# Second layer of a transformer on 8 cores: attention values normalised transposed, residual through TensorE, four expert score buffers, last root by logarithm

**Profile.** One profiled execution on the slowest core, in us unless ns is written; L12 is line 12 of the kernel. 1 busy time (PEld: TensorE's weight loads), 2 busy tenths in 40 slices (PEclk: granted clock), 3 DMA queues, 4 the chain that ended last, 5 costly groups with the idle time before them and its releaser, 6 DMA issues. The chain is left out here.

```text
span 254.0 us, 4905 instructions; the slowest of 8 cores (248.9 to 254.0 us)
## 1 busy us (share of the span) xinstructions
PE 226.1 (89%) x1784; PEld 186.2 (73%) x1784; DVE 158.5 (62%) x509; ACT 124.2 (49%) x247; POOL 44.9 (18%) x67
## 2 busy tenths in 40 slices
PE   5897899999999978879999999999888988787991
PEld 5873477667757645567999999999677668666991
DVE  5389999999887574856262536365696333535225
ACT  3391057657678563157682247371703752325750
POOL 3792520000435040015003000000000034001000
PEclk9998589999999995776999999999977999999998
DMA  6964750000020053000030022645300000000000
GB/s 139 270 171 99 218 182 0 3 1 3 3 83 1 3 182 87 0 3 0 4 103 4 10 72 95 169 112 135 73 3 0 0 3 0 3 0 5 0 0 10
DMA packets 7391, 14.28 MB, mean 56 GB/s; under 512 B 883, under 2 KB 1736, under 8 KB 7368
## 3 DMA queue, kind: packets, MB, share of 16 engines
q1 hardware_dynamic: 7368, 13.97, 20.0%
HBM read 12.86 MB, written 0.07 MB: 51 GB/s over the span
## 5 line engine op out<-in xcount | busy, mean ns | idle before, releaser
L571 ACT ACTIVATE P<-ps_sc 128x1024 f32<-128x1024 f32 (+2 forms) x46 | 43.5, 985 | 44.4 <-PE ps_sc L775 32.2
L1030 DVE TENSOR_REDUCE m_raw<-ps_ring 128x1 f32<-128x512 f32 (+1 forms) x96 | 53.0, 595 | 7.3 <-PE ps_ring L713 4.0
L581 ACT ACTIVATE P<-ps_sc,cols 128x256 f32<-128x256 f32 (+1 forms) x96 | 33.8, 444 | 23.2 <-PE ps_sc L880 18.5
L893 PE MATMUL ps_ring<-w,P 128*128 128x128 f32 x320 | 38.3, 275 | 0.0
L893 PEld LDWEIGHTS ps_ring<-w,P 128*128 128x128 f32 x320 | 36.9, 192 | 0.3
L703 PE MATMUL ps_ring<-k_m,q 128*128 128x512 f32 x64 | 27.1, 499 | 1.8 <-DMA k_m<-k_st 0.5
L1174 DVE SCALAR_TENSOR_TENSOR x<-ps_ring,comb,x 128x128 f32<-128x128 f32 x39 | 12.2, 347 | 23.8 <-PE ps_ring L893 23.8
L528 ACT ACTIVATE hi_part<-ps_ring,cols 128x256 fp32r<-128x256 f32 (+2 forms) x40 | 17.5, 524 | 10.4 <-PE ps_ring L663 9.3
L775 PE MATMUL ps_sc<-q,k_m 128*128 128x256 f32 x128 | 21.2, 294 | 0.5 <-DVE q L1065 0.5
L775 PEld LDWEIGHTS ps_sc<-q,k_m 128*128 128x128 f32 x128 | 19.2, 197 | 3.2 <-DVE q L1065 1.1
L805 PE MATMUL ps_of<-P,v_aug 128*32 128x256 f32 (+1 forms) x384 | 21.2, 348 | 0.0
(11 more groups left out here) (163 smaller groups left out, 387.2 us busy)
## 6 DMA issues: line engine op xcount, KB each, us to landing
w<-in_w SPq DMA_DIRECT2D x24, 256.0 KB, 3.6
watt<-in_watt SPq DMA_DIRECT2D x4, 512.0 KB, 5.0
w_raw<-in_w SPq DMA_DIRECT2D x8, 256.0 KB, 3.5
k_m<-k_st SPq DMA_DIRECT2D x8, 128.0 KB, 2.4
rows<-in_rows SPq DMA_DIRECT2D x1, 896.0 KB, 9.6
watt<-in_watt SPq DMA_DIRECT2D x4, 128.0 KB, 5.2
w_raw<-in_mask SPq DMA_DIRECT2D x2, 256.0 KB, 9.5
x<-in_x SPq DMA_DIRECT2D x1, 256.0 KB, 3.4
```

The costliest lines, as they stand in the source:

```text
L571: act.activation(P[t % PRING][0:p, :, 0:w], ps_sc[t % 2][0:p, :, 0:w], ACT.Exp, scale=float(HD) ** -0.5, **hidden_keys).then_inc(wide_done, 1)
L581: ins = act.activation(dst, src, ACT.Gelu, bias=col(COL_B1 + (L * E + e) * NC + c))
L893: ins = pe.matmul(bank[:, i * 128:(i + 1) * 128], hidden(P[t % PRING], L, c)[:, i * 128:(i + 1) * 128], w, start=c == 0, stop=c == NC - 1)
L1030: dve.tensor_reduce(raw[:, t, g, j:j + 1], bank[:, 0:S if a == 0 else S // HALVES], AX.X, ALU.max).then_inc(bank_done, 1)
```

**Old kernel.**

| | before |
|---|---|
| device time, 3 runs | 254.43, 256.65, 268.63 us; median 256.65 us |
| profiled execution | 256.07 us; span of the slowest core 254.0 us |
| busy, share of the span | TensorE 89%, VectorE 62%, ScalarE 49%, GpSimd 18% |
| second self-attention from its last exponentials to its normalisation | 204 to 212 us |
| attention to the context, to its normalisation | 212 to 230 us |
| expert stage | 231 to 249 us |
| last normalisation and store | 249 to 254 us |
| granted TensorE clock from 207 to 248.8 us | 1.00 |
| chain that ended last, largest line | L893 (second product of the experts) 3% of the span |

**Computes.**

```python
x = layernorm(x + attn(x, x, x, ..., causal=True), ln1_g, ln1_b)
x = layernorm(x + attn(x, ctx, ctx, ..., causal=False), ln2_g, ln2_b)
x = layernorm(x + moe(x, ...), ln3_g, ln3_b)

# attn: 16 heads of 8 columns, all float32
a = softmax(scores); o = einsum('bhqk,bkhd->bqhd', a, V); return o @ wo + bo
# moe: 8 experts, 128 -> 512 -> 128
h = gelu(x @ w1[e] + b1[e]); out = sum over e of combine[:, e] * (h @ w2[e] + b2[e])
# layernorm: (x - mean) / sqrt(var + 1e-5) * g + b
```

**Patch.**

- In the second layer each half of the values stays as it lies, columns by tokens. A product with a 0/1 matrix (W_SUM) gives the sum of its head to each row; VectorE takes the reciprocal of that 128x128 tile and multiplies the values by it. The output weights are laid out by the same rows, with zeros at unused ones, so the output projection is two products, one for each half.
- The residual enters the same PSUM bank as a product with the identity. The two normalisations read their input from that bank.
- The hidden layer of an expert takes one bank; in the second layer two experts share a ps_sc buffer, so four are in flight. The order of the steps at the end of the expert stage changes a little.
- The last normalisation takes its root as the others of its layer do: exp(-0.5 ln(v)) on ScalarE, with a table load, and one Newton step in place of three from an integer guess.

The diff, cut:

```diff
@@ -26,8 +26,9 @@
 BIG = 1e30
 R = 32
 HR = 3 * HD
-WATT = 2 * NG * 128 + 2 * 128
+WATT = 2 * NG * 128 + 4 * 128
 W_K, W_Q, W_V, W_O = 0, NG * 128, 2 * NG * 128, 2 * NG * 128 + 128
+W_SUM = W_O + 2 * 128
 COL_BQ, COL_BQ_LO, COL_BK, COL_BK_LO = 0, 4 * NG, 8 * NG, 12 * NG
 COL_LO_Q, COL_LO_K = 16 * NG, 16 * NG + 1
@@ -43,7 +44,7 @@
 ROW_BV, ROW_BO, ROW_LN = 0, 4, 8
 NROW = 14
 ROOT_GUESS, NEWTON = 0x5F3759DF, 3
-BY_LOG = [("sa",), ("ctx",), ("ln1",), ("ln2",)]
+BY_LOG = [("sa",), ("ctx",), ("ln1",), ("ln2",), ("ln3",)]
 EXP_TABLES, GELU_TABLES = "natural_log_exp_and_others", "gelu_and_others"
 PRING = 6
 RAW = 2
@@ -52,6 +53,9 @@
 WARM_UP = 20
+OF_NORM = {("ln1",): ("oproj", 2, 0), ("ln2",): ("oproj", 3, 0)}
 def is_self(a):
@@ -138,12 +142,12 @@
     max 2 0 1; max 2 0 0; max 2 0 1; mcols 2 0 0; wload; max 2 0 1 *2; mt 2 0 0; max 2 0 1 *3; wload; unit 2 0 0;
     max 2 0 1 *3; unit 2 0 0; max 2 0 1 *2; mcols 2 0 1; vproj 2; unit 2 0 0; wload; mt 2 0 1; unit 2 0 0; av 2 0 0;
     unit 2 0 1 *2; wload; av 2 0 0; oev 2 0 0; unit 2 0 1 *2; ckproj 1; av 2 0 1 *2; wload *2; oev 2 0 1; otr 2 0 1;
-    cvproj 1; otr 2 0 0; fill 4; aturn 2 0; fill 3; oproj 2 0; norma ln1; normb ln1; normc ln1; resid 3 0; fill 20;
-    turn ln1; fill 4; qproj 3 0 0; fill 10; max 3 0 0 *2; mcols 3 0 0; fill 7; mt 3 0 0; qproj 3 0 1; unit 3 0 0 *2;
-    fill 4; max 3 0 1 *2; mcols 3 0 1; av 3 0 0; oev 3 0 0; fill 2; mt 3 0 1; fill 3; unit 3 0 1 *2; fill 5;
-    av 3 0 1; oev 3 0 1; otr 3 0 0; otr 3 0 1; fill 4; aturn 3 0; fill 3; oproj 3 0; norma ln2; normb ln2; normc ln2;
-    resid 4 0; fill 20; turn ln2; fill 4; route 1 0; rsoft 1 0; fc1 1 0 *2; rgate 1 0; fc1 1 0 *2; fc2 1 0 *2;
-    fc1 1 0 *2; fc2 1 0; fc1 1 0; gturn 1 0; fc2 1 0 *2; gbias 1 0; fc1 1 0; fc2 1 0 *3; norma ln3; normb ln3; final
+    cvproj 1; otr 2 0 0; fill 4; fill 3; oproj 2 0; norma ln1; normb ln1; normc ln1; resid 3 0; fill 20; turn ln1;
+    fill 4; qproj 3 0 0; fill 10; max 3 0 0 *2; mcols 3 0 0; fill 7; mt 3 0 0; qproj 3 0 1; unit 3 0 0 *2; fill 4;
+    max 3 0 1 *2; mcols 3 0 1; av 3 0 0; oev 3 0 0; fill 2; mt 3 0 1; fill 3; unit 3 0 1 *2; fill 5; av 3 0 1;
+    oev 3 0 1; otr 3 0 0; otr 3 0 1; fill 4; fill 3; oproj 3 0; norma ln2; normb ln2; normc ln2; resid 4 0; fill 20;
+    turn ln2; fill 4; route 1 0; rsoft 1 0; fc1 1 0 *2; rgate 1 0; fc1 1 0 *2; fc2 1 0 *2; fc1 1 0 *2; fc2 1 0 *2;
+    gturn 1 0; fc1 1 0; fc2 1 0; fc1 1 0; gbias 1 0; fc2 1 0 *3; norma ln3; normb ln3; final
 """
@@ -357,9 +361,13 @@
             nq = 128 * q_tiles(a)
             return [(g * nq, nq, COL_BQ + a * NG + 2 * gp + g, (COL_BQ_LO - COL_BQ, COL_LO_Q)) for g in range(2)]
-        def hidden(t, L, c):
-            return t[:, c // 2, (c % 2) * 256:(c % 2 + 1) * 256] if L == 0 else t[:, 0, c * 128:(c + 1) * 128]
+        def hidden(t, L, c, part=0):
+            return t[:, c // 2, (c % 2) * 256:(c % 2 + 1) * 256] if L == 0 else t[:, part, c * 128:(c + 1) * 128]
+        def part_of(t, L):
+            return t // 2 % 2 if L == 1 else 0
         block = ctx.enter_context(nc.Block())
@@ -465,7 +473,7 @@
                     else:
                         r0 = ROW_LN + (0 if a == 3 else 2)
-                        pool.wait_ge(xhat_ready, ORD["normc", "ln1" if a == 3 else "ln2"] + 1)
+                        wait_done(pool, OF_NORM[("ln1" if a == 3 else "ln2",)])
                         link(pool.tensor_tensor(res[:, ts, :], xhat[:, ts, :], row(r0), ALU.mult))
                         pool.tensor_tensor(res[:, ts, :], res[:, ts, :], row(r0 + 1), ALU.add).then_inc(res_ready, 1)
                 elif s[0] == "maskr":
@@ -641,7 +649,10 @@
                         wait_tokens_done(pe, 0, n[1])
                         turn_tiles(x, tiles_of(n), bank).then_inc(bank_written, 1)
                     else:
-                        pe.wait_ge(xhat_ready, ORD[("normc",) + n] + 1)
+                        if n in OF_NORM:
+                            wait_done(pe, OF_NORM[n])
+                        else:
+                            pe.wait_ge(xhat_ready, ORD[("normc",) + n] + 1)
                         turn_tiles(xhat, tiles_of(n), bank).then_inc(bank_written, 1)
                 elif s[0] == "kproj":
                     a, gp, kh = s[1:]
@@ -811,6 +822,12 @@
                         pe.wait_ge(o_ready, SELF_OEV[("oev",) + s[1:]] + 1)
                     else:
                         wait_done(pe, ("av",) + s[1:] + (n_av(s[1]) - 1,))
+                    if s[1] >= 2:
+                        pe.wait_ge(watt_loaded[s[1]][1], 16)
+                        pe.matmul(bank[:, 0:128], watt[s[1]][:, W_SUM:W_SUM + 128], o_sb[s[1] % 2][i % 2][:, 0:128],
+                                  start=True, stop=True).then_inc(bank_written, 1)
+                        continue
                     for t in range(q_tiles(s[1])):
                         c = slice(t * 128, (t + 1) * 128)
                         ins = pe.transpose(bank[:, c], o_sb[s[1] % 2][i % 2][:, c], ident[:, :])
@@ -823,6 +840,17 @@
                 elif s[0] == "oproj":
                     a, h = s[1:]
                     pe.wait_ge(watt_loaded[a][1], 16)
+                    if a >= 2:
+                        pe.wait_ge(res_ready, ORD["resid", a, h] + 1)
+                        pe.matmul(bank[:, 0:128], ident[:, :], res[:, 0, :], start=True, stop=False)
+                        for gp in range(2):
+                            wait_done(pe, ("otr", a, h, gp))
+                            part = slice(gp * 128, (gp + 1) * 128)
+                            ins = pe.matmul(bank[:, 0:128], aT[:, part], watt[a][:, W_O:W_O + 2 * 128][:, part],
+                                            start=False, stop=gp == 1)
+                        ins.then_inc(bank_written, 1)
+                        continue
                     wait_done(pe, ("aturn", a, h))
                     for t in range(q_tiles(a)):
                         c = queries(a, h).start + t * 128
@@ -864,14 +892,9 @@
                         pe.wait_ge(expert_loaded[e], 32)
                         if e == 0:
                             wait_done(pe, ("turn", "ln2"))
-                    if t >= 2:
-                        pe.wait_ge(wide_done, t - 1)
-                    else:
-                        for o in EARLY[2 * t:2 * t + 2]:
-                            wait_done(pe, o)
+                    pe.wait_ge(wide_done, t - 1 if L == 0 or e < 2 else t - 3)
                     for c in range(NC):
-                        dst, m = hidden(ps_sc[t % 2], L, c), slice(c * 128, (c + 1) * 128)
+                        dst, m = hidden(ps_sc[t % 2], L, c, part_of(t, L)), slice(c * 128, (c + 1) * 128)
                         if L == 0:
                             n = slice(h * HT * 128, (h + 1) * HT * 128)
@@ -911,6 +934,8 @@
             dve.wait_ge(ident_ready, 1)
             dve.tensor_copy(ident_r[:, :], ident[:, :]).then_inc(ident_ready, 1)
             for s in PLAN:
+                if s[0] == "oproj" and s[1] >= 2:
+                    continue
                 if s[0] in ("kproj", "qproj", "ckproj", "vproj", "cvproj", "mt", "otr", "oproj", "route", "gbias", "max",
                             "fc2"):
                     wait_written(dve, s)
@@ -920,6 +945,8 @@
                     n = s[1:]
                     i, ts = NORMS.index(n), tiles_of(n)
                     p, src, dst = (SE, ctx_x, ctx_hat) if n[0] == "ctx" else (128, x, xhat)
+                    if n[0] in ("ln1", "ln2"):
+                        src = by_tile(bank_of(OF_NORM[n])[:, 0:128])
                     nt = ts.stop - ts.start
                     v, y, sq = rstd[0:p, i, 0, 0:nt], rstd[0:p, i, 1, 0:nt], rstd[0:p, i, 2, 0:nt]
                 if s[0] == "norma":
@@ -929,9 +956,10 @@
                     elif n[0] == "sa":
                         dve.wait_ge(x_loaded, 16)
                     else:
-                        before = {"caq": ("oproj", 0, n[-1]), "moe": ("oproj", 1, n[-1]), "ln1": ("oproj", 2, 0),
-                                  "ln2": ("oproj", 3, 0)}
-                        if n[0] in before:
+                        before = {"caq": ("oproj", 0, n[-1]), "moe": ("oproj", 1, n[-1])}
+                        if n in OF_NORM:
+                            wait_written(dve, OF_NORM[n])
+                        elif n[0] in before:
                             wait_done(dve, before[n[0]])
                         else:
                             wait_tokens_done(dve, 1, 0)
@@ -973,7 +1001,7 @@
                     for t in range(nt):
                         ins = dve.tensor_scalar(dst[:, ts.start + t, :], src[:, ts.start + t, :], mv[0:p, i, t, 0:1],
                                                 rstd[0:p, i, 1, t:t + 1], ALU.subtract, ALU.mult)
-                    ins.then_inc(xhat_ready, 1)
+                    ins.then_inc(signals(OF_NORM[n])[1] if n in OF_NORM else xhat_ready, 1)
                 elif s in SPLIT:
                     i = SPLIT[s]
@@ -1074,6 +1102,12 @@
```

(18 more changed lines are left out.)

**Estimate beforehand.** It took the kernel to be bound by a chain through TensorE, VectorE and ScalarE, in the expert stage by TensorE. 1.0 us lost, 1.5 and 0.9 gained made 1.4 us faster: 254.8 us, range 251.7 to 257.0.

**After the run.** Run time went down by 0.5%.

The change made the kernel slightly faster. The median fell from 255.89 us to 254.54 us (20 runs each); the ratio is 0.995, with a 95% interval of 0.9931 to 0.9969. A ratio of 0.995 is 1.28 us of 255.89. Two runs of before, at 263.6 and 268.63 us, were disturbed and are left out of the ratio.

The account below looks back on a forecast made before the run.

Parts of the forecast that it names:

- the expert stage: Second layer's experts: four halves of score buffer spare TensorE's 1.55 us wait for the first GELU; 1.5 us gained.
- the attentions: Ends of the second layer's two attentions: reciprocals of whole tiles replace transpose, copy and residual add; together 1.0 us lost.
- the last root: Last normalisation: moments to last step 2.20 us before, 1.30 us by logarithm, table load in ScalarE's idle time; 0.9 us gained.
- the attention to the context: Its end in the second layer: normalisation's first step moves from about 228.2 to 228.6; 0.4 us lost.
- The wide reciprocal: VectorE, end of each second-layer attention: reciprocal of a 128x128 tile per half, about 6.5 ns a column, 0.97 us each.
- the self-attention: Its end in the second layer, where the context's values stand between the halves: 0.6 us lost.
- ScalarE's pace: In the expert stage, said to give back little of TensorE's saved 1.55 us wait, leaving 1.5 us gained.
- The faster rival: Second layer's attentions: contiguous reciprocal costs 0.3 us, 1.7 us gained instead of 1.0 lost, kernel 252.1 us; chance 0.2.
- The slower alternative: TensorE, idle longer behind reciprocals, gets 0.7 of its clock through the expert stage: 16 us become 21, kernel 260 us.

**Why the prediction was close, and where its terms were off.**

The prediction was 254.8 us; the median is 254.54. Its sum was 1.4 us faster; the runs show 1.28 us. That these lie so close is partly luck: the loss of the attentions was put 0.4 us too low and the gain of the expert stage 0.28 us too low, and the two errors nearly cancel.

**The main cause.** The small gain is what is left of three parts in series: the ends of the two attentions, the expert stage and the last root. The expert stage became 1.78 us shorter and the last root 0.91 us; the two attentions, with the normalisations that read their result, became 1.40 us longer. With the attentions alone put back as they were the kernel took 253.0 us, a ratio of 0.9905 to the kernel before, against 0.995 for the whole change. The intervals of the two ratios overlap a little; in the traces the end of the attention to the context went from 3.58 back to 3.14 us.

**The wide reciprocal.** The prediction named two widths from the trace of before, 0.194 us at 8 columns and 0.259 us at 16, took about 6.5 ns a column, and estimated 0.97 us for 128 columns. It measured 0.944 to 0.958 us. The mechanism held, and it carried the sign of the attentions' part; the size was partly luck. The two figures named give 8.1 ns a column and 1.17 us at 128, and with that price the four reciprocals would have cost 0.8 us more and the forecast gain would have been 0.6 us. With the 0.21 us that other 8-column rows show, the line gives 6.1 ns and 0.95 us. With a plain multiply of the same shape in its place, which leaves the division out, the kernel took 251.25 us, and the two stretches were 2.15 us shorter. The Trainium skill, page "VectorE: DVE Perf Modes", section "First, the fixed hardware budget", says that a reciprocal is an iterated divide with a repeat count of 8. The trace agrees that it is slow per column: with 0.20 us at 8 columns, (0.952 - 0.20) / 120 is 6.3 ns. Read as eight cycles a column of the 0.96 GHz clock of that page's section "Specifications" it would be 8.3 ns, an estimate, and the measured 6.3 ns decides.

**The attentions.** The prediction put 0.4 us for the attention to the context and 0.6 us for the self-attention, 1.0 us lost together. They lost 0.44 and 0.84 us. The self-attention was the term mis-sized: its second half's multiply took 0.39 us and not 0.29, and its two last products ran one behind the other, both after the second multiply. They took 0.71 us together, where the one still open in the attention to the context took 0.49. The output projection takes half 0 first, and the self-attention divides half 0 last; in the attention to the context one of the two products ran early. The 0.06 us that each normalisation loses by reading PSUM was not in the sum.

**The expert stage.** The prediction counted 1.5 us gained, a little less than TensorE's wait of 1.55 us, because ScalarE's pace would give some back. It gave nothing back: 1.78 us. In the trace of before the products of the second pair of experts started 235.11 - 231.52 = 3.59 us after those of the first, and two experts' products take 1.79 us of that, so the gap was 1.8 us; the idle time in brackets starts at the modelled end of the products and is shorter. The wait was for a score buffer, and the first GELU that frees it ran late, behind a load of ScalarE's tables that took 1.28 us and lay on the chain; with four buffers the chain no longer passes through it. With two buffers and the old order alone put back, the 1.55 us wait returned and the stage took 17.44 us. The order gained nothing after that point: from the first expert's second product to the last accumulation the kernel before took 11.64 us and the changed one 11.72 us.

**The last root.** 0.9 us was forecast and 0.91 us measured, and the table load of 1.28 us was over 1.77 us ahead of its use. With the Newton steps alone put back the stretch took 2.20 us again; the run's time, a ratio of 0.9988 with an interval of 0.9949 to 1.0027, is too coarse to show the 0.91 us. The Trainium skill, page "ScalarE: Activation LUTs", section "What ACT_TABLE_LOAD costs", gives about 1.28 us for the load, and the trace agrees, and 1.38 us of drain beside it. The traces here show no such drain: in the expert stage ScalarE's exponential ends at 234.09 us, the load starts at 234.10 us and the first GELU at 235.40 us, 1.30 us later.

**The two alternatives.** The faster rival, a reciprocal at the ordinary rate, was said to make the attentions gain 1.7 us against before. The run with the plain multiply shows only (3.43 - 3.19) + (3.14 - 2.51) = 0.87 us: in the attention to the context TensorE's fill products and the residual's product then set the end, and in the self-attention VectorE's two multiplies took 0.52 and 0.42 us, where 0.33 was assumed. With the 0.12 us that the normalisations lose and the measured gains of the other two parts, the stretches make such a kernel 0.87 - 0.12 + 1.78 + 0.91 = 3.44 us faster, where the rival counted 1.7 + 1.5 + 0.9 = 4.1. The run's time does not tell these apart: its ratio of 0.9856, 252.2 of 255.89 us, lies near the rival's 252.1. What refutes the rival is that the reciprocal took 0.95 us and not 0.3. The slower alternative, a lower clock in the expert stage, did not come: TensorE waited up to 1.2 us for the values in the self-attention, and the granted clock was 1.00 from 207 to 248.5 us. Its price was also put too low, since 16 us of a stage that TensorE sets are 16 / 0.7 = 22.9 us at 0.7 of the clock, and not 21.

**What to carry to other kernels.**

When a chain of short steps is cut, price what replaces it by the width it works on: eight sums per row cost 0.2 us to invert, the same sums spread over 128 columns 0.95 us. The trace of before may hold the same operation at two widths. A line through them gave the sign here and the size only roughly: 8 and 16 columns lie close together, and the rows chosen move the value at 128 columns from 0.95 to 1.17 us. When a small net change is made of several parts, read each as the length of a stretch between two fixed instructions: the parts here added up to 1.29 us, where the runs gave 0.8 to 1.8.

**What the runs showed of the hardware.**

The reciprocal took 0.20 us at 8 columns, 0.256 us at 16 and 0.952 us at 128, about 6.3 ns a column, while a plain multiply of a 128x128 tile from PSUM, its fixed cost included, took 0.27 to 0.29 us.

A multiply of two 128x128 tiles in SBUF took 0.29 us in the attention to the context, where GpSimd was idle, and 0.29 and 0.39 us in the self-attention, where GpSimd ran its four tensor_scalar operations over 4.21 us; in the run with the plain multiply the two there took 0.52 and 0.42 us. The Trainium skill, page "GPSIMD Engine Reference", section "1. Specifications", says that GpSimd shares its SBUF interface with VectorE and that VectorE instructions with two SBUF inputs contend with it. Three of the four times beside GpSimd fit that and one, 0.29 us, shows no delay; no run here took GpSimd away, so the cause is not shown.
